# Four masked score tiles issued as one block over four row groups, behind the transposes, in a 16-head causal attention

**Trace summary.** One profiled execution on the slowest core, in us unless ns is written; L12 is line 12 of the kernel. 1 busy time (PEld: TensorE's weight loads), 2 busy tenths in 40 slices (PEclk: granted clock), 3 DMA queues, 4 the chain that ended last, 5 costly groups with the idle time before them and its releaser, 6 DMA issues.

```text
span 1091.5 us, 21391 instructions
## 1 busy us (share of the span) xinstructions
PE 1006.2 (92%) x7492; PEld 840.4 (77%) x7492; DVE 712.1 (65%) x1438; ACT 453.7 (42%) x1365; POOL 395.2 (36%) x446
## 2 busy tenths in 40 slices
PE   3999999999999999977878999987999999987997
PEld 3888888888888888866767888875777777765885
DVE  5577676767676767647996334342357777787984
ACT  2544343434343434344413443433334544443552
POOL 3165454545454545427734342530000000101331
PEclk9999999999999999997888999996579999998997
DMA  9210000000000000002020000000000000000000
GB/s 376 90 81 2 1 1 0 0 0 0 0 0 0 0 0 0 0 1 70 13 53 1 1 0 0 0 0 1 1 1 2 1 0 0 0 1 1 20 19 39
DMA packets 5384, 21.14 MB, mean 19 GB/s; under 512 B 1848, under 2 KB 2112, under 8 KB 4384
## 3 DMA queue, kind: packets, MB, share of 16 engines
q1 hardware_dynamic: 4224, 18.51, 4.5%
q0 software_dynamic: 544, 1.44, 0.5%
q10 hardware_dynamic: 576, 0.66, 0.2%
HBM read 18.51 MB, written 2.10 MB: 19 GB/s over the span
## 4 chain that ended last, share of the span: by engine, by line
PE 60%; issue 16%; DVE 12%; POOL 5%; ACT 4%; DMA 1%; ACTq 0%; POOLq 0%; DVEq 0%
PE ps L452 7%; PE ps L748 6%; PE ps L454 5%; PE ps L453 5%; PE ps L587 5%; POOL hT_lo L1767 4%; PE ps L522 4%; PE ps L539 3%; PE ps L761 3%; PE ps L568 2%; PE ps L776 2%; DVE arena L1258 2%; PE ps L553 2%; PE ps L826 1%; PE ps L742 1%
## 5 line engine op out<-in xcount | busy, mean ns | idle before, releaser
L1686 POOL TENSOR_TENSOR arena<-arena 96x256 f32<-96x256 f32 x256 | 208.9, 835 | 214.7 <-DVE arena L1258 214.6
L943 ACT ACTIVATE arena<-ps,arena 128x128 f32<-128x128 f32 x256 | 90.4, 365 | 198.6 <-DVE arena L1268 190.8
L1257 DVE TENSOR_TENSOR arena<-ps,rope_c 96x512 f32<-96x512 f32 x128 | 87.8, 686 | 128.3 <-PE ps L454 128.2
L452 PE MATMUL ps<-xn_lo,wc_hi 128*96 (+1 forms) x512 | 154.1, 301 | 1.0 <-ACTq L316 0.9
L919 ACT ACTIVATE arena<-ps 128x256 f32<-128x256 f32 (+2 forms) x260 | 110.0, 479 | 106.1 <-PE ps L553 44.7
L454 PE MATMUL ps<-xn_hi,wc_hi 128*96 (+1 forms) x512 | 143.4, 280 | 0.0
L453 PE MATMUL ps<-xn_hi,wc_lo 128*96 (+1 forms) x512 | 143.0, 279 | 0.0
L1767 POOL TENSOR_TENSOR hT_lo<-arena,hT_hi 128x512 fp32r<-128x512 f32 x64 | 83.7, 1330 | 111.4 <-ACT hT_hi L1054 111.3
L1112 ACT ACTIVATE late<-ps,arena 128x128 f32<-128x128 f32 x256 | 73.0, 368 | 103.9 <-DVE arena L1484 103.9
L452 PEld LDWEIGHTS ps<-xn_lo,wc_hi 128*96 128x96 f32 x512 | 82.3, 161 | 29.0 <-issue 18.5
L1384 DVE SCALAR_TENSOR_TENSOR x<-ps,arena,x 128x256 f32 (+1 forms) x128 | 53.1, 477 | 73.1 <-PE ps L454 73.0
(11 more groups left out here) (206 smaller groups left out, 2244.1 us busy)
## 6 DMA issues: line engine op xcount, KB each, us to landing
arena<-in_L_ffn_fc_w SPq DMA_DIRECT2D x2, 2048.0 KB, 9.9
x<-in_x SPq DMA_DIRECT2D x2, 1024.0 KB, 7.5
arena<-in_L_xattn_Wq SPq DMA_DIRECT2D x2, 1024.0 KB, 12.5
arena<-in_L_xattn_Wo SPq DMA_DIRECT2D x1, 2048.0 KB, 22.9
out_x<-x SPq DMA_DIRECT2D x4, 512.0 KB, 2.6
arena<-in_L_xattn_w_kc_q SPq DMA_DIRECT2D x2, 768.0 KB, 14.0
arena<-in_L_xattn_W_qr SPq DMA_DIRECT2D x1, 768.0 KB, 17.0
arena<-in_L_ffn_w_down SPq DMA_DIRECT2D x1, 704.0 KB, 4.0
```

Of the source, the lines that this page charges most:

```text
L452: mm(o, w_hi, m_lo, start=start, stop=False)
L943: last = nc.scalar.activation(prob[:, p % 4, k, :], bank(SB + k // 2)[:, (k % 2) * P:(k % 2 + 1) * P], ACT.Exp, bias=nmax[:, p % 2, k:k + ...
L1257: V.tensor_tensor(t1[:, h, :], q, rc, ALU.mult)
L1686: last = G.tensor_tensor(roped[:, p % 2, h, lo:lo + GT], t1[:, h, lo:lo + GT], t2[:, h, other:other + GT], ALU.add)
```

**Timings so far.**

| what | value |
|---|---|
| measured time, median of 3 runs | 1093.22 us (1086.74 to 1093.3) |
| span of the profiled execution | 1091.5 us |
| TensorE matmuls busy, whole span | 1006.2 us (92%) |
| VectorE / ScalarE busy, whole span | 712.1 us (65%) / 453.7 us (42%) |
| 761 to 800 us: TensorE busy, granted clock | 38.24 of 39 us, 0.65 |
| 850 to 900 us: TensorE / VectorE / ScalarE busy, clock | 49.33 / 38.37 / 24.43 of 50 us, 1.00 |
| 900 to 950 us: TensorE / VectorE / ScalarE busy, clock | 49.34 / 38.71 / 24.78 of 50 us, 1.00 |
| 978 to 1000 us: TensorE busy, granted clock | 15.72 of 22 us, 0.77 |

**Task.**

```python
def _L1_xattn_ref(q, latent_kv, Wq, Wkv_expand, Wout):
    qp = q @ Wq.T
    kv = latent_kv @ Wkv_expand.T
    k, v = jnp.split(kv, 2, axis=-1)
    qh, kh, vh = ...                      # (b, 16 heads, s, 16)
    scores = jnp.einsum('bhqd,bhkd->bhqk', qh, kh) * inv_sqrt_d
    scores = jnp.where(causal, scores, jnp.finfo(scores.dtype).min)
    attn = jax.nn.softmax(scores, axis=-1)
    out = jnp.einsum('bhqk,bhkd->bhqd', attn, vh)
    return out.transpose(0, 2, 1, 3).reshape(b, sq, H) @ Wout.T
```

**Patch.** The scores of a whole block are issued in the block's first step (k % 4 == 0), and the three other steps issue none. First come the four masks, one for each bank, then sixteen products in four rounds, so that four products in a row read four different groups of 32 rows and write four different banks. The wait before them is now for the exponentials of all four steps of the previous block, since all four banks are written. The scores' semaphore is still raised once per bank, by each bank's last product. In TensorE's program the mixing and the transposes of a step now stand ahead of its scores.

```diff
+        ROWS3 = 4
...
                 if k % 8 == 0:
                     pe.wait_ge(pj_out, 3 * half + 3)
-                wait(pe, s3_exp, f - 3)
-                mm(bank(w), identb[:], mask[:].rearrange("p k l -> p (k l)"), start=True, stop=False)
-                r = slice(32 * w, 32 * w + 32)
+                if k % ROWS3 != 0:
+                    return
+                wait(pe, s3_exp, f + ROWS3 - 4)
+                for v in range(w, w + ROWS3):
+                    mm(bank(v), identb[:], mask[:].rearrange("p k l -> p (k l)"), start=True, stop=False)
                 t = slice(b * P, (b + 1) * P)
                 for ct in range(DC):
                     for e in range(2):
                         o = 2 * ct + e
-                        last = mm(bank(w)[:, o * P:(o + 1) * P], q3[r, k // 8, e, ct, t], k3[r, k // 8, ct, t],
-                                  start=False, stop=(o == 3))
-                last.then_inc(s3_mm, 1)
+                        for v in range(w, w + ROWS3):
+                            r = slice(32 * v, 32 * v + 32)
+                            last = mm(bank(v)[:, o * P:(o + 1) * P], q3[r, k // 8, e, ct, t], k3[r, k // 8, ct, t],
+                                      start=False, stop=(o == 3))
+                            if o == 3:
+                                last.then_inc(s3_mm, 1)
...
             def body3(g, i):
                 project(g, i)
+                mix3(g, i)
+                transpose3(g, i)
                 scores3(g, i)
                 turn_weights(g, i)
-                mix3(g, i)
                 turn_back(g, i)
-                transpose3(g, i)
                 project_out(g, i)
```

**Predicted.** TensorE bounds the stage before; after, a ring of four score banks: 8.3, 0.7, 1.14, 0.3 and 2.3 us, put at 12.8 to 13 against 12.7 us a block. Forecast 1097 us, no clear change; 1078 if faster, toward 1120 or 1140 if slower.

**After the run.** Run time went up by 1.8%.

The changed kernel takes 1111.17 us (median of 4 runs, 1108.95 to 1112.55) against 1090.38 us beside it: a ratio of 1.0179 with a 95% interval of 1.0149 to 1.0208. It is 1.8% slower. The forecast was no clear change at 1097 us.

The account below looks back on a forecast made before the run.

Parts of the forecast that it names:

- the ring: Score banks: all four must be free before any is written; maxima, exponentials, handovers, masks and products take 12.8 to 13 us.
- TensorE bounds the stage before: Stage before the change, 850 to 950 us: TensorE busy 49.3 of 50 us, VectorE 38.5; 12.7 us a block.
- takes some 3.5 us a block from it: TensorE's masks and products: from about 5.8 us for four steps to about 2.3 us, so TensorE no longer bounds the stage.
- four row groups overlap: Products on TensorE: four row groups run side by side, all products of a block in 1.15 to 1.5 us.
- the term for handovers: Between engines, in the sum of a block's waits: about 0.3 us beside row maxima, exponentials, masks and products.
- named as a danger: TensorE's clock at 0.77: masks, products and transposes grow by 1 to 2 us a block, toward 1120 us; no chance given.
- the start of the stage wins something back: First steps, clock 0.65 and TensorE full: some of the 2 to 5 us loss over 16 blocks is won back.
- The way to a faster end: VectorE no longer waits for each step's products and runs its 8.3 us in 7.2: 1078 us; no chance given.
- the products would add 2.7 us a block: Products on TensorE, if the row groups did not overlap: some 2.7 us a block, toward 1140 us; no chance given.

**Why the prediction was wrong.**

The main cause of the 1.8% is one copy on ScalarE. In the new order TensorE's scores stand behind the step's mixing. The mixing of a block's first step writes the single bank 5, and so waits until ScalarE has copied the previous block's mixed values out of it; ScalarE's program puts that copy behind the fourth step's exponentials. So copy, mixing and transposes came into the ring from the exponentials to the next block's scores: 1.5 us a block in which masks and products could have run. With that copy moved ahead of the exponentials, and nothing else changed, the kernel took 1079.26 us in place of 1111.17 (ratios to the kernel before, each measured beside it, of 0.9869 and 1.0179): the 32 us are more than the whole loss, and without that wait the kernel is 1.3% faster than before the change. TensorE's wait for the copy fell from 20.8 to 2.9 us between 800 and 960 us. Some 8 of the 20.8 us of loss came through TensorE's clock, which fell in most of the longer gaps that the wait left.

Point by point:

- That TensorE bounds the stage before: right, it was busy 49 of 50 us. That the change takes some 3.5 us a block from it: right for masks and products, which took 2.1 us a block from the first start to the last end (893.21 to 895.33) in place of four times 1.4. TensorE's whole busy time at full clock fell less, from 12.5 to 9.9 us a block.
- That four row groups overlap: right, and fully. A block's 32 product records lasted 1.17 us, where one step's 8 lasted 1.15 us, so the same work takes a quarter of the time (4 x 1.15 / 1.17 = 3.9). The Trainium skill's page "TensorE: Matmul & The Clock Gate", section "Why this matters for your kernels", says that products over different groups of 32 rows run side by side, and gives 3.07 times for four tiles of another width; the trace here is above that figure.
- That the four banks close a ring over row maxima, exponentials, masks and products, which then sets the pace: right. Its parts were 8.0 us from the first to the fourth row maximum (8.3 forecast), 0.7 and 1.1 us as forecast, and 2.1 us from the masks' start to the next row maximum (2.3 forecast). The terms of the forecast, 8.3, 0.7, 1.14, 0.3 and 2.3 us, add up to 12.7 us a block and not to the 12.8 to 13 written; this alone would have left no change, and it does not explain the miss.
- The step that failed is the term for handovers in that ring, 0.3 us in the sum. From the end of the exponentials to the first mask it measured 1.5 us, because I took the masks to wait for the exponentials alone. The diff had put mixing and transposes ahead of them in TensorE's program, and I checked what the scores wait for, but not what the work now ahead of them waits for. That is 1.2 us a block more than the sum allowed; the other terms came out 0.5 us smaller together, and a block at full clock was 13.4 us instead of 12.7. With the order of the program put back and the block issue kept, the masks waited for the exponentials alone, a block at full clock took 12.3 to 12.6 us, and the kernel 1091.79 us, level with before.
- The clock was named as a danger, 1 to 2 us a block toward 1120 us, but left out of the 1097 us; it came true in part. Where the wait left TensorE idle for 2.7 to 2.8 us, the clock fell from 2.4 to 1.2 GHz behind four of six gaps in the middle eleven blocks, with masks of 1.91 us and products of up to 2.09 us instead of 1.03 and 1.17; these four blocks lost 1.6 to 2.7 us each. The same gap did not always do it: after 2.80 us at 822 us and 2.72 us at 849 us the masks still ran at full clock. With the gap filled with mask products that nobody reads, the kernel took 1103.09 us, 8.1 us less, which is the clock's measured share of the 20.8 us; it is likely a lower bound, as the clock still fell in some other places. The same section of that page of the Trainium skill advises to leave TensorE no long idle gaps between bursts, since its clock then drops to half; the gaps here are shorter than those it warns of, and the clock fell behind four of the six all the same.
- That the start of the stage wins something back: right, 3.9 us by the fourth block.
- The way to a faster end that I named, VectorE running its part in 7.2 us, did not happen: 8.0 us. The kernel did become faster with the copy out of the way (1079.26 us), but because the ring's wait was gone; that this is close to the 1078 us of that rival is chance.
- That the products would add 2.7 us a block if the row groups did not overlap does not follow from the forecast's own rows, which give 3.1 to 3.5 us (four times 1.15 less 1.15 to 1.5). Since the groups overlapped, nothing rests on it.

The new order is not harmful in itself, nor harmless. With scores issued step by step the new order alone took 1206.62 us, 114 us more than the kernel before. There too TensorE waited for the copy of the mixed values, 18.2 us in eleven blocks, but most of the loss was the clock: it fell to a mean of 0.76 in a stage in which TensorE had no slack, so that its work in these blocks took 184.3 us in place of 138.5. With the block issue TensorE does have slack (busy 117 of 156 us in the eleven blocks), which is a likely reason why the same order cost only 1.8% there. With the copy early, the new order is better than the old (1079.26 against 1091.79 us). Mixing and transposes then run during the fourth exponentials, a block at full clock takes 12.0 to 12.4 us against 12.3 to 12.6, and the mean clock in the eleven blocks was 0.97 against 0.95; no run shows what each of the two is worth.

What stays open: why the clock fell behind some gaps and held behind others of the same length. The 2.7 us lost behind the stage in the profiled execution were not followed up; the mean clock from there on was 0.86 against 0.89, which may be their cause.

**What to carry to other kernels.**

When work is moved behind other work in one engine's program, list the waits of what now stands ahead of it, follow each to the engine that releases it, and see where the release stands in that engine's own program: here one copy, one place too late, turned a gain of 1.3% into a loss of 1.8%. When an engine is freed of work in a stage with single buffers, the new pace is the ring through those buffers; sum every term of it, and ask of each gap in it whether TensorE's clock will hold. An order that suits one way of issuing can be ruinous with another, so test the two parts of such a change apart.

**What the runs showed of the hardware.**

Sixteen products over four groups of 32 rows, each group into its own PSUM bank, took as long as four products over one group (32 records in 1.17 us against 8 in 1.15). The granted clock did not answer to a gap's length alone: after nearly equal gaps of 2.7 to 2.8 us it fell in some blocks and held in others, and with those gaps filled it fell at other places where the row shows TensorE busy 11.49 of 14 us. Where TensorE had no slack, with the new order alone and scores issued step by step, a fall of the clock was paid in full: at a mean clock of 0.76 it was busy for 184.3 us with what took 138.5 us at 1.00.
